# One gathered chunk in every fourth group of edges fetched row by row from SyncE's queue

## The edit

Eight groups, numbers 2, 6, 10 and so on to 30, have their twelfth chunk taken out of GpSimd's gather. Its 128 rows are fetched by SyncE: 128 source numbers are loaded to one partition, 16 at a time are read into registers, and for each row one transfer of 1056 bytes is issued, whose address in the table comes from the register. The rows of one chunk are spread over four turns of SyncE's loop over groups: 32 rows two turns ahead, 40 one turn ahead, 40 in the group's own turn and 16 in the turn behind it. SyncE issues the rows of a turn after the turn's targets. The first two turns, which had nothing, run as soon as the table is complete. VectorE waits for the rows of such a group before its scores.

```diff
--- before.py
+++ after.py
@@ -64,6 +64,10 @@
 EARLY_NORMS = 13
 PARTS = 3
 XS = 4
+
+SINGLES = list(range(2, NG - 2, 4))
+SINGLE_ROWS = {-2: (0, 32), -1: (32, 72), 0: (72, 112), 1: (112, P)}
+REGS = 16
 
 BLOCKS = 7
 BLOCK_TILES = [NT // BLOCKS + (i < NT % BLOCKS) for i in range(BLOCKS)]
@@ -213,6 +217,7 @@
         ones = sb("ones", [P, P])
         avg = sb("avg", [P, P])
         col_i = sb("col_i", [P, 1], I32)
+        row_index = sb("row_index", [1, P], I32)
         col_f = sb("col_f", [P, 1])
         src_l = sb("src_l", [P, NG, EC], I32)
         dst_f = sb("dst_f", [P, NG, EC])
@@ -298,7 +303,7 @@
 
         s = {}
         for names_ in (
-            "x_pad x_last wa_in w_in b_in w_mix w_ffn edge_fill edges idn ablk_zero consts",
+            "index_in rows_fetched x_pad x_last wa_in w_in b_in w_mix w_ffn edge_fill edges idn ablk_zero consts",
             "vchain achain gchain rsq_in rsq_out",
             "wt_ready wt_mm wa_ready wa_mm wx_ready hst_done rng_ready rng_mm dst_in d16_ready d16_out",
             "rows_in xs_ready sym_tr tr_done fs_ready proj_mm hp_ready tout",
@@ -342,6 +347,10 @@
         def tiles_of(b):
 
             return range(FIRST_TILE[b], FIRST_TILE[b] + BLOCK_TILES[b])
+
+        def gathered(g):
+
+            return CHUNKS[g] - (g in SINGLES)
 
         def output_of(n, i, j):
 
@@ -421,6 +430,37 @@
                 if whole_ < BLOCK_TILES[b]:
                     sp.dma_start(xst[b % 2][0:LASTN, whole_, :], a["x"][(NT - 1) * P:N, :]).then_inc(x_back[b % 2], 16)
 
+            index_regs = [sp.alloc_register(f"row_index{i}") for i in range(REGS)]
+
+            def load_index(q):
+                e = (q * EC + EC - 1) * P
+                sp.dma_start(row_index[:, :], a["src"][e:e + P][None, :]).then_inc(s["index_in"], 16)
+
+            def fetch_rows(q, lo, hi):
+                for start in range(lo, hi, REGS):
+                    regs = index_regs[:min(REGS, hi - start)]
+                    sp.load(regs, row_index[0:1, start:start + len(regs)])
+                    for i, reg in enumerate(regs):
+                        node = nc.s_assert_within(sp.snap(reg), 0, N - 1, skip_runtime_bounds_check_because="sources are node numbers")
+                        row = G[q % SLOTS][start + i:start + i + 1, EC - 1, :]
+                        sp.dma_start(row, table[bass.ds(node, 1), :]).then_inc(s["rows_fetched"], 16)
+
+            def single_rows(g):
+                for q in SINGLES:
+                    if g - q not in SINGLE_ROWS:
+                        continue
+                    lo, hi = SINGLE_ROWS[g - q]
+                    if lo == 0:
+                        sp.wait_ge(s["index_in"], 16 * (SINGLES.index(q) + 1))
+                        need(sp, s["g_free"], q - SLOTS + 1)
+                    fetch_rows(q, lo, hi)
+                    if hi == P and q != SINGLES[-1]:
+                        load_index(SINGLES[SINGLES.index(q) + 1])
+
+            load_index(SINGLES[0])
+            sp.wait_ge(s["tout"], 16 * NT)
+            for g in range(2):
+                single_rows(g)
             for g in range(2, NG):
                 if g == NT + MIX0 + 4:
                     sp.wait_ge(s["o_tr"], NT)
@@ -486,7 +527,7 @@
                     need(pool, s["msg_ready"], grp - LEAD)
                 elif grp == 3:
                     pool.wait_ge(s["cov_mm"], 1)
-                for c in range(CHUNKS[grp]):
+                for c in range(gathered(grp)):
                     if paced and c == 5:
                         need(pool, s["hte_ready"], grp - LEAD + 2)
                     if paced and c == 9 and t < NT:
@@ -1366,7 +1407,9 @@
 
                 ch, par = CHUNKS[g], g % 2
                 z = zed[par][:, 0:ch, :]
-                dve.wait_ge(gath[g % SLOTS], sum(16 * CHUNKS[i] for i in range(g % SLOTS, g + 1, SLOTS)))
+                dve.wait_ge(gath[g % SLOTS], sum(16 * gathered(i) for i in range(g % SLOTS, g + 1, SLOTS)))
+                if g in SINGLES:
+                    dve.wait_ge(s["rows_fetched"], 16 * P * (SINGLES.index(g) + 1))
                 dve.wait_ge(s["hte_ready"], g + 1)
                 V.tensor_reduce(z, parts_of(ch), AX.X, ALU.add).then_inc(s["z_part"], 1)
                 dve.wait_ge(s["z_part"], g + 1)
```

## The program it belongs to

```python
h_prime = (x @ W + b).reshape(n, K, F_OUT)             # n x 8 x 32
e = leaky_relu(h_src[src] + h_trg[trg], 0.2)           # per edge and head
exp_e = jnp.exp(e - jnp.max(e))
denom = segment_sum(exp_e, trg, n)
alpha = exp_e / (denom[trg] + 1e-10)
msg = h_prime[src] * alpha[:, :, None]                 # a gathered row per edge
out = segment_sum(msg, trg, n)
```

## Where the time went without the edit

| what | value |
| --- | --- |
| median of 3 runs | 1014.13 us (1013.27 to 1014.13) |
| profiled execution: its own time, and its span | 1012.54 us, 1010.6 us |
| mean granted TensorE clock | 0.954 of full speed |
| TensorE busy | 909.9 us, 90% |
| VectorE busy | 799.4 us, 79% |
| ScalarE busy | 588.2 us, 58% |
| GpSimd busy | 377.2 us, 37% |
| chain that ended last, by line | gathers (line 494) 26%; three lines of the experts' matmuls 9% each |

### One profiled run, no edit

How to read it: one execution, slowest core, us unless ns; L and a number is a source line. 1 busy time by engine, 2 the same in 40 slices (tenths; PEclk the granted TensorE clock), 3 DMA queues, 4 the chain that set the end, 5 groups by cost and what they waited for, 6 DMA issues and landing times.

```text
span 1010.6 us, 14669 instructions
## 1 busy us (share of the span) xinstructions
PE 909.9 (90%) x4984; PEld 789.2 (78%) x4984; DVE 799.4 (79%) x1517; ACT 588.2 (58%) x1206; POOL 377.2 (37%) x408
## 2 busy tenths in 40 slices
PE   6997899999889889888646789999999999999997
PEld 5786688888778778777434678999988888898986
DVE  6778799998888888998796788775565777786867
ACT  4740356666556566666154566767656767676664
POOL 0177767777777777777773000000000000000000
PEclk9988899999989999999868799999999999999999
DMA  8434544555455455455563002001000010100013
GB/s 256 156 106 137 140 127 130 141 141 142 124 139 140 124 140 140 124 141 141 163 195 101 0 18 76 16 2 32 1 17 16 1 32 1 32 1 1 1 37 91
DMA packets 50361, 89.00 MB, mean 88 GB/s; under 512 B 9732, under 2 KB 33336, under 8 KB 50267
## 3 DMA queue, kind: packets, MB, share of 16 engines
q0 software_dynamic: 18768, 52.88, 19.4%
q1 hardware_dynamic: 30780, 34.66, 11.2%
q10 hardware_dynamic: 719, 0.27, 0.1%
HBM read 81.10 MB, written 6.68 MB: 87 GB/s over the span
## 4 chain that ended last, share of the span: by engine, by line
PE 45%; POOL 26%; DVE 12%; issue 11%; ACT 5%; DMA 1%; DVEq 0%; POOLq 0%; ACTq 0%
POOL G L494 26%; PE bank L1046 9%; PE bank L1048 9%; PE bank L1047 9%; PE bank L1110 2%; PE bank L1113 2%; PE bank L840 2%; PE bank L919 2%; PE bank L875 1%; DVE G L1425 1%; PE bank L1111 1%; PE bank L1112 1%; PE bank L954 1%; ACT hid L744 1%; PE bank L833 1%
## 5 line engine op out<-in xcount | busy, mean ns | idle before, releaser
L494 POOL DMA_INDIRECT G<-projected_rows,src_l x391 | 374.5, 958 | 164.5 <-issue 117.9
L744 ACT ACTIVATE hid<-bank,faff 128x512 f32<-128x512 f32 (+2 forms) x224 | 157.5, 722 | 111.2 <-PE bank L1048 109.4
L919 PE MATMUL bank<-G,oh 128*128 128x264 f32 x782 | 189.1, 401 | 22.3 <-DVE G L1425 22.1
L919 PEld LDWEIGHTS bank<-G,oh 128*128 128x128 f32 x782 | 153.9, 198 | 51.0 <-DVE G L1425 24.1
L1425 DVE TENSOR_TENSOR G<-G,bank 128x3072 f32<-128x3072 f32 (+1 forms) x33 | 109.1, 3307 | 0.0
L1719 DVE TENSOR_TENSOR hil<-hid,hil 128x1024 fp32r<-128x1024 f32 (+2 forms) x56 | 60.8, 1086 | 48.3 <-ACT hil L752 48.3
L1046 PE MATMUL bank<-frh,ew 128*128 128x512 f32 (+3 forms) x228 | 84.4, 370 | 4.4 <-DVE frl L1694 4.4
L1048 PE MATMUL bank<-frh,ew 128*128 128x512 f32 (+3 forms) x228 | 82.9, 363 | 0.0
L1047 PE MATMUL bank<-frl,ew 128*128 128x512 f32 (+3 forms) x228 | 82.8, 363 | 0.0
L1046 PE MATMUL bank<-hil,ew 128*128 128x512 f32 (+2 forms) x224 | 81.7, 365 | 0.0
L1048 PE MATMUL bank<-hil,ew 128*128 128x512 f32 (+2 forms) x224 | 81.2, 362 | 0.0
(11 more groups left out here) (344 smaller groups left out, 2056.3 us busy)
## 6 DMA issues: line engine op xcount, KB each, us to landing
dstb<-targets SPq DMA_DIRECT2D x32, 384.0 KB, 3.8
G<-projected_rows,src_l POOLq DMA_INDIRECT x391, 2.8
projected_rows<-sums SPq DMA_DIRECT2D x25, 132.0 KB, 2.1
x_in<-in_x SPq DMA_DIRECT2D x3, 1024.0 KB, 9.6
out<-feat_rows SPq DMA_DIRECT2D x23, 128.0 KB, 2.2
U<-in_x SPq DMA_DIRECT2D x4, 512.0 KB, 5.9
TT<-in_W SPq DMA_DIRECT2D x8, 256.0 KB, 3.4
wqkv<-in_W SPq DMA_DIRECT2D x8, 256.0 KB, 3.7
```

The lines of the kernel that those rows point to most:

```text
L494: g.indirect_dma_start(out=G[slot][:, c, :], out_offset=None, in_=table[:, :], in_offset=bass.IndirectOffsetOnAxis(ap=src_l[:, grp, c:c + ...
L744: A.activation(hid[layer][:, m, 0:cols], bank[2 * layer + m][:, 0:cols], ACT.Relu, bias=faff[:, 2 * layer + 1, j:j + 1], scale=faff[:, 2 * ...
L919: ins = T.matmul(b_seg[g % 2][:, 0:ROW], oh[g % 2][:, c, :], G[g % SLOTS][:, c, :], start=(c == 0), stop=(c == ch - 1))
```

## Forecast, written ahead of the run

The prediction took GpSimd's rate of gathers to set the pace of the groups, with SyncE's added row transfers hidden. Of 10.1 us saved there, about 9 us would arrive: 1014 - 9 = 1005 us, range 1002 to 1042.

## Measured

The edit cost 12.1% of the run time.

The change made the kernel slower: 1135.81 us median of 8 runs (1133.87 to 1138.61) against 1013.4 us median of 8 (1012.38 to 1014.13), a ratio of 1.1208 with a 95% interval of 1.1195 to 1.1221.

A forecast was written before the change was run, and what follows sets the result against it.

The forecast's parts named there:

- GpSimd sets the pace, and eight gathers less give about 9 us: Stage of the groups: gathers set the pace; 8 fewer save 10.1 us of GpSimd's stream, about 9 us at the end.
- The price of a row: SyncE's queue: 0.33 us per small transfer, estimated 0.40 us per row with register load and address arithmetic, 51 us in all.
- The time that the rows have: SyncE's queue: four groups last 58.7 us, less targets 57.3 us, so a row may cost 0.45 us; the queue keeps up.
- That the last 16 rows of a chunk are issued with a whole group's time left before the scores: SyncE's queue: the last 16 rows, 6.4 us, go out a whole group before VectorE's scores need them; landing is hidden.
- The way to the slower side, 1050 us: Rival: a row costs SyncE 0.50 us, 65.4 us per four groups against 60; SyncE paces, about 1050 us; slower: 0.36.

## Review

### Why the prediction was wrong

The main cause: the rows of a chunk are issued one after another on SyncE's queue, 66.1 us for 128 rows with their register loads and the three target transfers among them, and they can't start before the slot is released and must have landed before the scores. With the 9.8 us from one chunk's scores to the next slot's release and 1.3 us of landing this is a ring of 77.2 us for four groups, which took 53.9 to 62.0 us before. With as many transfers of the same size at fixed addresses the kernel took 1005.12 us, in place of 1135.81; with one register load in place of 72 it took 1062.23 us. The seven rings, from the scores of group 2 to those of group 30, took 534.7 us in place of 412.2, a difference of 122.4 us, as large as the loss.

**GpSimd sets the pace, and eight gathers less give about 9 us: borne out where the queue is cheap.** With fixed addresses the kernel was 8.4 us faster than the kernel before in the same series (1005.12 and 1013.56 us), and the last group's scores started at 535.32 in place of 544.25 us. One detail was wrong: the gathers set the pace of the stage only from about the eleventh group. The kernel before went from the scores of group 2 to those of group 10 in 109.2 us, 13.6 us for each group, and VectorE waited for no gather in that time.

**The price of a row: the step that failed first.** The prediction took 0.33 us from twelve small transfers and made it 0.40 with the register load and the address arithmetic. The measured 66.1 us less three targets at 0.40 us give 64.9 / 128 = 0.51 us. It is made of three parts. The transfer at a fixed address costs 0.295 us. Addressing from a register brings it to about 0.415: 228 ns for the transfer, 44 and 29 ns for two register instructions, and the gaps between them. The nine register loads of a chunk add 10.8 us, 0.08 us for each row; the prediction counted eight, but 40 rows are not a multiple of 16 and take three loads. Not the small transfer itself but what stands around it was mis-sized, by 0.11 us times 128, or 14 us for each chunk. This is the chain of waits in the kernel after the change, one load of 16 registers and the first two rows behind it, the shortest pieces left out; the numbers are the start and the duration in us:

```profile
104.74 1.16 SPq L442
105.92 0.05 SPq L444
105.97 0.04 issue
106.07 0.26 SPq L446
106.33 0.05 issue
106.39 0.04 SPq L444
106.43 0.04 issue
106.53 0.23 SPq L446
```

The Trainium skill, "DMA: Bandwidth & Descriptors", section "Latency and other measured facts", gives about 600 ns as the floor of such a load. The trace agrees: its 72 loads took 772 to 1366 ns, none less.

**The time that the rows have: the second step that failed.** The prediction set the queue's work against the length of four groups, 58.7 us, and found room for 0.45 us per row. But a chunk's rows have less: the time from the release of their slot to their group's scores. In the kernel with fixed addresses, in which the rows delay nothing, that was 45.6 us (171.69 to 217.25) to 52.4 us (342.71 to 395.11) for the seven chunks behind the first. Less 1.3 us of landing and 1.1 us of targets it leaves 0.34 to 0.39 us for a row. So even the forecast 0.40 would not have fitted: an estimate from these numbers is a ring of 9.8 + 51.2 + 1.1 + 1.3 = 63.4 us against 58.9 on average before, and so a slower kernel, by some 30 us over seven rings. The nearest run, with 0.42 us for a row and one register load, was 4.8% slower. That this limit acts, and not the average load of the queue, is shown by fetching only four chunks, one in eight groups: SyncE then stood 218.3 us waiting for the release of target buffers, and still the kernel took 1056.11 us, 4.2% more than the kernel before.

The release itself came late. The slot into which group 14's rows go was last used by group 9, and TensorE had summed group 9's rows by 255.40 us, but the release came at 271.7 us. VectorE's program raises it only behind the scores of group 10 and the start of its messages, and those scores waited for group 10's fetched rows. What an earlier release would give was not run.

**That the last 16 rows of a chunk are issued with a whole group's time left before the scores: wrong.** They stand behind 112 other rows in a queue that works in order. Their turn is late when those are late; the last was issued at 337.87 us and the scores started at 339.14. It held only where a row was cheap: with fixed addresses they were issued from 15.0 to 10.0 us before the scores (380.12 to 385.11, and 395.11 us).

**The way to the slower side, 1050 us: the right mechanism, too small.** It had the queue as the pace, at 0.50 us a row and 65.4 us for four groups, and it had the delay of the targets. It did not have the wait for the slot, nor the 2.8 us from the last row's issue over the scores and the next targets to the next chunk's first load. With the rows sent to a tile that needs no release, while GpSimd gathered all chunks as before, the ring was 68.9 us and the kernel took 1087.14 us. The remaining 8.3 us in each ring are the wait for the slot in sequence with the issue; in the kernel's time it is 48.7 us (1135.81 less 1087.14).

**The targets' waits are a consequence.** They stand in the queue behind up to 40 rows, 20 us, and VectorE waited 58.3 us for them. But the ring closes over the rows: with four chunks, or with the rows in a tile of their own, VectorE's waits for targets shrank to 18.6 and 15.9 us, and the waits at the scores remained (49.6 and 83.7 us). Only before the last fetched group of the kernel after the change did two waits for targets, 12.5 and 8.9 us, stand in place of the wait at the scores.

### What to carry to other kernels

Price work moved to an idle queue by its own issue time, with every instruction around the transfer: loads of registers and address arithmetic made a row that costs 0.295 us at a fixed address cost 0.51. And compare it not with the average period but with the time between the release of the buffer and its first reader; if it doesn't fit there, fetching less often only makes the loss rarer. Look also where the release stands in the program of the engine that gives it: here it stood behind the very scores that waited for the rows. 128 row transfers replaced one gather of 1.25 us by 66 us of another queue's time, which pays only while all of it is hidden.

### What the runs showed of the hardware that I had not expected

- A load of registers from SBUF on SyncE's queue took 1.16 us in the middle for 72 loads, and about 0.8 us for the eight-register ones (0.77 us at 100.17 us in the chain of waits). Nine of them were a sixth of a chunk's 66 us.
- The 1024 transfers of 1056 bytes disturbed the others little: a gather took GpSimd 958 ns before and after. The targets took 3.8 and 3.7 us from issue to landing, and 4.1 us with fixed addresses, where the small transfers came faster. How long a gather took to land after the change isn't shown.
